# One scatter-add of whole rows for each routed block, where two of half rows were used

**Profiler page.** How to read it: one execution, slowest core, us unless ns; L and a number is a source line. 1 busy time by engine, 2 the same in 40 slices (tenths; PEclk the granted TensorE clock), 3 DMA queues, 4 the chain that set the end, 5 groups by cost and what they waited for, 6 DMA issues and landing times.

```text
span 3651.8 us, 47555 instructions; the slowest of 8 cores (3629.3 to 3651.8 us)
## 1 busy us (share of the span) xinstructions
PE 3573.4 (98%) x18266; PEld 1713.3 (47%) x18266; DVE 978.1 (27%) x1800; ACT 554.9 (15%) x774; POOL 603.6 (17%) x770
## 2 busy tenths in 40 slices
PE   5999999999999999999999999999999999999998
PEld 3555555455444444444444444444444444444444
DVE  6755555555300332111000100001001111111111
ACT  4422222222100121000000000000001111111111
POOL 3200000000000110001111000000003444444443
PEclk9999999999999999999999999999999999999999
DMA  9399888999678886498999999577986595959547
GB/s 241 50 135 132 111 112 110 136 143 137 157 188 204 223 243 58 80 126 100 116 116 113 140 149 152 146 193 193 222 210 194 126 287 133 254 110 274 141 78 194
DMA packets 175587, 568.63 MB, mean 156 GB/s; under 512 B 47747, under 2 KB 80643, under 8 KB 162307
## 3 DMA queue, kind: packets, MB, share of 16 engines
q0 software_dynamic: 100000, 363.52, 60.8%
q1 hardware_dynamic: 63014, 176.77, 17.2%
q10 hardware_dynamic: 12352, 25.31, 1.9%
HBM read 1027.31 MB, written 205.07 MB: 337 GB/s over the span
## 4 chain that ended last, share of the span: by engine, by line
PE 94%; DMA 4%; DVE 1%; issue 1%; POOL 0%; ACT 0%; DVEq 0%; SPq 0%; ACTq 0%; POOLq 0%
PE p L576 14%; PE p L459 12%; PE p L483 12%; PE p L490 12%; PE p L434 12%; PE p L551 11%; PE p L426 9%; PE p L597 7%; PE p L421 1%; PE p L417 1%; DMA xg<-x,meta 1%; DMA ring<-wi 1%; DMA ach<-ad 1%; DMA out<-ysb,idy 1%; PE pb L606 0%
## 5 line engine op out<-in xcount | busy, mean ns | idle before, releaser
L483 PE MATMUL p<-x2T,ring 128*128 128x512 bf16 x2048 | 467.9, 382 | 9.1 <-issue 9.1
L490 PE MATMUL p<-x2T,ring 128*128 128x512 bf16 x2048 | 462.9, 379 | 1.3 <-DVE ab L777 1.3
L434 PE MATMUL p<-xT,ring 128*128 128x512 bf16 x2048 | 462.9, 379 | 0.0
L459 PE MATMUL p<-wo,hch 128*128 128x512 bf16 x2048 | 444.5, 379 | 0.9 <-DVE xrb L760 0.9
L551 PE MATMUL p<-wd,ach 128*128 128x512 bf16 x2048 | 442.7, 379 | 0.7 <-DMA ach<-ad 0.7
L426 PE MATMUL p<-xT,ring 128*128 128x512 bf16 x1536 | 348.8, 380 | 3.3 <-ACT xT L932 3.3
L483 PEld LDWEIGHTS p<-x2T,ring 128*128 128x128 bf16 x2048 | 201.2, 98 | 253.4 <-issue 16.0
L490 PEld LDWEIGHTS p<-x2T,ring 128*128 128x128 bf16 x2048 | 200.4, 98 | 243.2 <-issue 2.0
L551 PEld LDWEIGHTS p<-wd,ach 128*128 128x128 bf16 x2048 | 200.2, 98 | 242.6 <-issue 2.0
L459 PEld LDWEIGHTS p<-wo,hch 128*128 128x128 bf16 x2048 | 199.8, 98 | 239.7 <-issue 1.4
L434 PEld LDWEIGHTS p<-xT,ring 128*128 128x128 bf16 x2048 | 200.2, 98 | 234.6
(11 more groups left out here) (148 smaller groups left out, 2352.7 us busy)
## 6 DMA issues: line engine op xcount, KB each, us to landing
xwb<-xw POOLq DMA_DIRECT2D x42, 2048.0 KB, 47.4
ring<-wi POOLq DMA_DIRECT2D x32, 1024.0 KB, 20.1
hch<-hd SPq DMA_DIRECT2D x16, 2048.0 KB, 10.5
ring<-su POOLq DMA_DIRECT2D x32, 1024.0 KB, 24.0
ach<-ad SPq DMA_DIRECT2D x16, 2048.0 KB, 10.9
xrb<-x SPq DMA_DIRECT2D x48, 512.0 KB, 11.6
xra<-x SPq DMA_DIRECT2D x16, 1024.0 KB, 19.1
hd<-hb SPq DMA_DIRECT2D x64, 256.0 KB, 14.6
```

Of the source, the lines that this page charges most:

```text
L434: ins = t.matmul(p[po + 1][:], w[:, (KD + k) * 128:(KD + k + 1) * 128], xk(k, 4 + c * 512, 512), start=k == 0, stop=k == KD - 1)
L459: ins = t.matmul(p[idx % 4][:], hch[n % 2][:, f * 256 + (tt % 2) * 128:f * 256 + (tt % 2) * 128 + 128], w[:, f * 1024 + cc * 512:f * 1024 ...
L483: ins = t.matmul(p[po][:], w[:, k * 128:(k + 1) * 128], xs(x2T, k)[:, c * 512:(c + 1) * 512], start=k == 0, stop=k == KD - 1)
L490: ins = t.matmul(p[po + 1][:], w[:, (KD + k) * 128:(KD + k + 1) * 128], xs(x2T, k)[:, c * 512:(c + 1) * 512], start=k == 0, stop=k == KD - 1)
```

**Starting point.**

| what | us |
|---|---|
| median of 3 runs | 3650.5 |
| profiled execution, its own time | 3653.54 |
| its span on the slowest core (core 7) | 3651.8 |
| spans of the other cores | 3629.3 to 3639.5 |
| TensorE busy on core 7 | 3573.4 (98%) |
| GpSimd busy on core 7 | 603.6 (17%) |
| software DMA queue, share of 16 engines, over the span | 60.8% |

**Task.**

```python
x = x + conv_block(_layernorm(x))          # gated causal convolution, 2048 -> 4096 -> 2048
x = x + ffn(_layernorm(x))

def ffn(x):                                # H = 2048, E = 8, TOPK = 2, I_MOE = 1024, I_SH = 4096
    probs = softmax(x @ w_gate)
    topk_w, topk_ids = top_k(probs, TOPK)
    topk_w = topk_w / sum(topk_w)
    combine = sum(topk_w[..., None] * one_hot(topk_ids, E), axis=1)
    gu = einsum('th,ehf->etf', x, w_gate_up)
    act = silu_and_mul(gu)
    eo = einsum('eti,eih->eth', act, w_down)
    routed = einsum('te,eth->th', combine, eo)
    shared = silu_and_mul(x @ w_sh_gate_up) @ w_sh_down
    return routed + shared
```

**Change tried.** A block's rows are added by one transfer of 128 whole rows (2048 f32 each), issued when all four groups are copied. Its indices are the row numbers in `meta`; the table of half-row numbers `idy`, which VectorE had computed once, is gone. One semaphore counts landed adds in place of two, and every copy to `ysb` waits for the whole add of the block before.

```diff
-            mrow = meta[:].rearrange("p (l two) -> p l two", two=2)[:, :, 0]
-            for c in range(2):
-                v.tensor_scalar(idy[:, c * NB:(c + 1) * NB], mrow, 2.0, float(c),
-                                ALU.mult, ALU.add).then_inc(v_li, 1)
...
                 if 0 < j < NB - 1:
-                    v.wait_ge(s_y[c // 2], 16 * j)
+                    v.wait_ge(s_y, 16 * j)
                 v.tensor_copy(dst[:, c * 512:(c + 1) * 512], p[4][:]).then_inc(v_y, 1)
...
                         if j >= 2:
-                            a.wait_ge(s_y[c // 2], 16 * (j - 1))
+                            a.wait_ge(s_y, 16 * (j - 1))
                         a.copy(ysb[:, c * 512:(c + 1) * 512], p[5][:]).then_inc(a_y, 1)
...
-            def add_y(j, c):
+            def add_y(j):
 
                 L = pos[j][1]
                 src = ysb if j < NB - 1 else ysl
-                g.wait_ge(v_y, 2 * j + c + 1)
-                g.wait_ge(a_y, 2 * j + c + 1)
+                g.wait_ge(v_y, 2 * j + 2)
+                g.wait_ge(a_y, 2 * j + 2)
                 if j:
-                    g.wait_ge(s_y[c], 16 * j)
+                    g.wait_ge(s_y, 16 * j)
                 g.indirect_dma_start(
-                    out_h.rearrange("r (h d) -> (r h) d", h=2),
-                    bass.IndirectOffsetOnAxis(idy[:, c * NB + L:c * NB + L + 1], 0),
-                    src[:, c * 1024:(c + 1) * 1024], None, compute_op=ALU.add).then_inc(s_y[c], 16)
+                    out_h, bass.IndirectOffsetOnAxis(meta[:, 2 * L:2 * L + 1], 0),
+                    src[:], None, compute_op=ALU.add).then_inc(s_y, 16)
...
                 if j:
-                    add_y(j - 1, 0)
-                    add_y(j - 1, 1)
+                    add_y(j - 1)
...
-            for c in range(2):
-                add_y(NB - 1, c)
-            for c in range(2):
-                g.wait_ge(s_y[c], 16 * NB)
+            add_y(NB - 1)
+            g.wait_ge(s_y, 16 * NB)
```

More of the change, by code:

```diff
@@ L215, in build_program @@
         widx = const("widx", [128, NB + 1], I32, 160)
-        idy = at("idy", [128, 2 * NB], I32, bst_at)
         sgr = [at("sgr0", [128, 512], BF16, RC + 256), const("sgr1", [128, 512], BF16, KB)]
@@ L271, in build_program @@
         v_wx = sem("dve_weight_index")
-        v_li = sem("dve_last_half_rows")
         s_ti = sem("table_init")
@@ L301, in build_program @@
         a_y = sem("act_y_out")
-        s_y = [sem("y_half%d_added" % i) for i in range(2)]
+        s_y = sem("y_added")
         block = ctx.enter_context(nc.Block())
@@ L1237, in _ @@
             rows(1)
-            g.wait_ge(v_li, 2)
             for j in range(NB):
@@ L1377, in _ @@
                     load_x1(u + 3)
-            for c in range(2):
-                s.wait_ge(s_y[c], 16 * NB)
+            s.wait_ge(s_y, 16 * NB)
             s.wait_ge(s_z, 16)
```

**Forecast.** The prediction took TensorE to bound the routed stage, broken only by waits for the staging buffer. It summed 3650.5 + 4 (two late blocks) + 2.5 (tail) = 3657.0 us, with a range of 3651.5 to 3664.5 us.

**Effect.** The kernel needs nearly the same time, 0.3% more.

The changed kernel is slower. Over the runs compared with the kernel before, the ratio is 1.003 with a 95% interval of 1.0019 to 1.0041, which on 3650.5 us is +11 us (+6.9 to +15), or about 3661.5 us. In some runs of every kernel four or all of the eight cores ran at a lower granted clock and took longer; the ratios leave those runs out, and where a profile was disturbed so, only its four other cores are read.

What follows compares the result with a forecast made beforehand.

Steps and rivals of the forecast that it cites:

- What bounds the stage, and the removed issues: Routed stage: TensorE bounds it; one 1.6 us GpSimd issue per block goes away, which nothing waits for.
- An ordinary block pays nothing: Blocks with ample slack: an add usually lands in about 7 us, so the later release of the staging buffer costs nothing.
- In the two late blocks it adds about 2 us each: Slowest core's two blocks already waiting for the staging buffer, 12.3 us in all: about 2 us more each.
- One block that just escaped may now wait for 0 to 4 us: Slowest core, a block that just escaped waiting for the staging buffer: a possible new wait of 0 to 4 us.
- The tail, 2.5 us for the bytes: Kernel's end: the half added early, during the last matmuls, now travels behind the last issue, 2.5 us more.
- The strongest way to the other side: Late blocks: half as many, twice as long packets pass sooner, both waits vanish, 3640.7 us; faster by over 0.2%: chance 0.05.
- The likeliest case: Whole kernel: time within 0.2% of before, chance 0.51; the forecast was 3657.0 us against 3650.5 us.

**Why the prediction was wrong.**

The loss has two causes. The main one: in the blocks in which expert weights are loaded, an add stands in the one software DMA queue behind megabytes of weights and lands just behind them, and the change lets nothing be copied into the staging buffer before the whole row has landed. A first half row landed 2.5 us after the last weights ahead of it (median of 39 adds), a whole row 4.9 us (37 adds), and in the two late blocks of core 7 the weights ahead landed 3.4 and 5.2 us later as well. TensorE's waits for the buffer rose from 27.5 to 77.2 us over eight cores, 6.2 us per core. With the weight loads made to skip their rows, they were 0 in the kernel before, and in the changed one 1.5 us on four cores that have 39.8 us with the loads. The smaller one is the tail, the stretch from the last add of the shared buffer to the end, 3.1 us per core.

- **What bounds the stage, and the removed issues: right.** The prediction held that TensorE bounds the routed stage and that nothing waits for GpSimd's issues. TensorE bounds it, and GpSimd's 39 fewer issues bought nothing: its busy time fell by 64 us and the kernel got slower.
- **An ordinary block pays nothing: right.** Where nothing is queued ahead, the whole-row add lands in 9.4 us and has 16.0 us; with the loads gone no wait is over 0.8 us.
- **"In the two late blocks it adds about 2 us each": the step that failed.** On core 7 it added 6.0 us (6.39 to 12.39) and 6.25 us (5.90 to 12.15). The prediction priced the bytes of the second half alone, 2.7 us, and held that "the bytes and the weights ahead of them stay the same". The bytes were about right: measured from the landing of the last weights ahead, the needed part of the add came 1.8 us later in one block (3.1 to 4.9) and 3.4 us later in the other (2.7 to 6.1). What it put at nothing is that these weights themselves, issued at the same point of the block as before, took longer to land, 36.4 us where it had been 31.2 and 34.8 where it had been 31.4. Together that is 7.0 and 6.8 us, less the short new wait of 0.80 and 0.41 us in the block before, by which everything was needed later.
- **Why the weights land later stays open.** Over the 29 such pieces of weights on all eight cores that took over 20 us to land before, it was 1.2 us on average, so the 5.2 and 3.4 us of core 7 are partly its own. In the block of the longest wait these weights took 31.5 us with the coupled release alone, 35.3 with the halves started late, and 36.4 and 36.6 us in the two kernels with whole-row adds; in the other late block the coupled release alone took 34.0 us too. With half-row transfers kept, the coupled release alone gave 53.5 us of waits over eight cores and a ratio of 1.0021, the late start alone 52.3 us and 1.0015, and both together 1.003. But both kernels with a late start in half rows also issued the weights 1.7 us later, which the change does not do, and each interval of the single edits reaches down to about 1. So coupling the release is shown to open about half of the waits, and what the later start adds in the changed kernel is not shown.
- **"One block that just escaped may now wait for 0 to 4 us": right on core 7,** where three new waits of 0.24 to 0.80 us opened, 1.45 us in all. The step had asked only about the slowest core; others had more: core 3 went from 0.2 us in one wait to 9.7 us in six, core 6 from 0 to 10.8 us.
- **The tail, 2.5 us for the bytes: mis-sized.** The prediction let the half that had travelled during the last matmuls travel behind the last issue. The bytes cost 3.0 us on core 7, but there it was 4.6 us in all. The missed part is that the last add waits for the whole add of the block before, only 10 us ahead of it, and is issued 1.6 us later after the last copy than it was. Over all cores the tail grew by 3.1 us on average, and it went back to 17.44 us (17.74 before the change, 20.85 with it) when only the last two blocks were added in half rows. The Trainium skill, page "DMA: Bandwidth & Descriptors", section "Two DMAs through the same engine are not ordered", says that the ordering a kernel author has is the completion semaphore; this wait cannot be left out for adds to the same rows, and the trace shows its price.
- **The strongest way to the other side, half as many and longer packets passing sooner: did not happen.** A whole-row add landed in 28.5 us where a half-row one took 25.8, and behind the weights one whole row takes as long (4.9 us) as two half rows (2.5 + 2.5). On cores 0 to 3 two late coupled halves made 54.8 us of waits, whole rows 37.4, one trace each; the two kernels take the same time.
- **The outcome.** The likeliest case was named as a change within 0.2% at +6.5 us; it was +11 us, 0.3%. The sum was 4.5 us short. On core 7 of the one pair of profiles the late blocks cost 8.3 us more than their term, the short new waits 1.45 us and the tail 2.1 us more than its own, but that core's stage grew by 19.2 us there, more than the time over all runs; so the late blocks are the largest part of the miss, and its exact size is not shown.

The Trainium skill, page "DMA: Bandwidth & Descriptors", section "Two DMAs through the same engine are not ordered", states that descriptors within one queue of one engine start in order. The traces agree: the queue is busy for 99.8% of the 60 us around the longest wait, and in that stretch the transfers land in the order in which they were issued, the add 4.9 us behind the last weights issued ahead of it. By that order the 3.3 us of later start cost nothing directly in such a block.

**What to carry to other kernels.**

Before merging two transfers out of a single staging buffer, ask which is the tightest block, not the usual one: the price is the later landing of the part that is needed first, and it falls where the queue is already full. To see whether a transfer is late by itself or by what stands ahead of it, compare its landing with that of the transfer issued before it, and not with its own issue. Halves that are issued as they become ready keep the slack, and cost only issue time on an engine that nobody waits for. At the end of a kernel whatever moved early beside the last matmuls comes onto the path when it is merged, together with any wait on the transfer before it.

**What the runs showed of the hardware.**

- GpSimd's issue of an indirect add takes the same time for 128 rows of 8 KB as for 128 rows of 4 KB (1.61 us median both), so halving the number of transfers halves the issue time. The landing is another matter: 9.4 us against 6.3 to 6.9 us with nothing queued ahead. The Trainium skill, page "Perfetto Trace Analysis", section "DMA Instruction — SWDGE (GPSIMD)", says that the profiler's end of such an instruction is the end of descriptor generation and not of the data movement; the trace agrees, with 1.61 us of instruction where the landing comes 9.4 to 28.5 us after its start.
- The 12.3 us of waits that the kernel before had on its slowest core are themselves made by the weight loads: with these skipped, its time fell by 0.47% (0.2 to 0.75%), 17 us, and all eight cores ended within 7 us of each other (3621.0 to 3627.7 us) where they had been 22 us apart.
- A long wait of TensorE costs more than its length. After the waits of 12.15 and 12.39 us the granted clock was 0.50 over the next 2 us, the lower of its two levels (1.2 GHz), and the next 16 matmuls took 5.70 and 5.53 us; after the three waits of 0.24 to 0.80 us they took 3.61 us. The kernel before has two such restarts on this core too (5.08 and 5.27 us), so they are no part of the difference there.
